# Choosing the per-token 32x32 weights with TensorE in place of masked sums

### Which function is being tuned?

```python
# x (128, 32, 512); itok_B_0_15: 128 ids of 0..15; L0_cond_weights (16, 32, 32)
x = x + einsum('bct,bcd->bdt', x, L0_cond_weights[itok_B_0_15])
x = x + (x @ B[id].T) @ A[id].T                    # rank 16, ids 3..7
x = x + gated MLP 512 -> 1376 -> 512 with rank-16 adapters
x = x + two-layer per-session MLP with gelu, masked by channel and by step
```

### Which lines change?

The host lays the 16 kinds out over the partitions: partition 32j+c holds row c of the kinds j, 4+j, 8+j and 12+j, and the identity's row c, so `w0raw` is 5 x 32 on each partition (80 KB in all; before 272 KB). VectorE adds the identity to every kind (`w0eye`), and ScalarE and VectorE split that into a high and a low part (`w0parts`). `chosen0` compares each partition's 4 kinds with the 16 ids of the core. For a group, VectorE makes four 128x128 0/1 matrices (`w0pick`: the identity's row times the comparison), and four products with them as stationaries and `w0parts` as moving operand (64 columns) sum the chosen rows in a PSUM bank; `w0_sum` adds high and low part, and `w0_plus` is as before. GpSimd picks nothing. x comes in four transfers of 256 KB in place of two of 512 KB, and the gathers of `aguraw` wait for the third. Five warming products come first, and one more between the choice of group 0 and that of group 1.

```diff
-WARM = 7
+WARM = 5
-POOL_PICK = (1, 3)
+KP = P // CH
+KG = NA0 // KP
@@ allocation @@
-        w0raw, w0i = place("w0raw", [P, CH, KINDS], F32), place("w0i", [P, G, P], F32)
-        chosen0, w0sel = place("chosen0", [P, G, KINDS], F32), place("w0sel", [P, G, CH], F32)
+        w0raw, w0i = place("w0raw", [P, KG + 1, CH], F32), place("w0i", [P, G, P], F32)
+        w0eye, w0parts = place("w0eye", [P, KG, CH], F32), place("w0parts", [P, KG, 2, CH], R32)
+        chosen0, w0sel = place("chosen0", [P, KG, NB], F32), place("w0sel", [P, G, CH], F32)
...
-        def pick_w0(engine, g):
-            return engine.tensor_tensor(w0pick[:, g], w0raw[:], chosen0[:, g, :].unsqueeze(1).broadcast_to([P, CH, KINDS]), ALU.mult)
+        def pick_w0(g):
+            return nc.vector.tensor_tensor(
+                w0pick[:, g].rearrange("p k (j c) -> p k j c", c=CH), chosen0[:, :, g * GB:(g + 1) * GB].unsqueeze(3).broadcast_to([P, KG, GB, CH]),
+                w0raw[:, KG, :].unsqueeze(1).unsqueeze(1).broadcast_to([P, KG, GB, CH]), ALU.mult)
+        def taken_w0(g):
+            return (turn[g] if g < 3 else rank)[:, 0:2 * CH]
@@ SyncE @@
-            def load_x(q):
-                sp.dma_start(xraw[:, 2 * q:2 * q + 2, :].rearrange("p g t -> p (g t)"),
-                             x[:, 2 * q * T:(2 * q + 2) * T]).then_inc(d_x[q], 16)
+            def load_x(g):
+                sp.dma_start(xraw[:, g, :], x[:, g * T:(g + 1) * T]).then_inc(d_x[g], 16)
@@ GpSimd @@
-            pool.wait_ge(d_w0, 16)
-            pool.wait_ge(s_chosen0, 1)
-            for g in POOL_PICK:
-                pick_w0(nc.gpsimd, g).then_inc(s_pick_pool, 1)
             pool.wait_ge(s_idx, 1)
-            pool.wait_ge(d_x[1], 16)
+            pool.wait_ge(d_x[2], 16)
@@ ScalarE, ahead of the first x1_high @@
+            act.wait_ge(s_w0eye, 1)
+            copy(w0parts[:, :, 0, :], w0eye[:], s_w0h)
@@ VectorE @@
             def w0_sum(g):
-                dve.wait_ge(s_pick_pool if g in POOL_PICK else s_pick_dve, g // 2 + 1)
-                nc.vector.tensor_reduce(w0sel[:, g, :], w0pick[:, g], axis=mybir.AxisListType.X, op=ALU.add).then_inc(s_summed, 1)
+                dve.wait_ge(s_taken, g + 1)
+                nc.vector.tensor_reduce(w0sel[:, g, :], taken_w0(g).rearrange("p (two d) -> p d two", two=2),
+                                        axis=mybir.AxisListType.X, op=ALU.add).then_inc(s_summed, 1)
...
-            nc.vector.memset(chosen0[:, :, NA0:KINDS], 1.0)
+            dve.wait_ge(d_w0, 16)
+            nc.vector.tensor_tensor(w0eye[:], w0raw[:, 0:KG, :], w0raw[:, KG, :].unsqueeze(1).broadcast_to([P, KG, CH]), ALU.add).then_inc(s_w0eye, 1)
+            dve.wait_ge(s_w0h, 1)
+            low(w0parts[:, :, 1, :], w0eye[:], w0parts[:, :, 0, :], s_w0l)
             dve.wait_ge(d_ids, 16)
-            nc.vector.tensor_tensor(chosen0[:, :, 0:NA0], idt[:, I_C0:I_C0 + G].unsqueeze(2).broadcast_to([P, G, NA0]),
-                                    idt[:, I_KIND:I_KIND + NA0].unsqueeze(1).broadcast_to([P, G, NA0]), ALU.is_equal).then_inc(s_chosen0, 1)
+            nc.vector.tensor_tensor(chosen0[:], idt[:, I_C0:I_C0 + NB].unsqueeze(1).broadcast_to([P, KG, NB]),
+                                    idt[:, I_KIND:I_KIND + KG].unsqueeze(2).broadcast_to([P, KG, NB]), ALU.is_equal).then_inc(s_chosen0, 1)
...
-            indices(idx2, I_C2, Q, I_P2, RK)
-            dve.wait_ge(d_w0, 16)
             dve.wait_ge(s_chosen0, 1)
-            pick_w0(nc.vector, 0).then_inc(s_pick_dve, 1)
+            pick_w0(0).then_inc(s_pick, 1)
+            pick_w0(1).then_inc(s_pick, 1)
             w0_sum(0)
             w0_plus(0)
+            indices(idx2, I_C2, Q, I_P2, RK)
+            pick_w0(2).then_inc(s_pick, 1)
             w0_sum(1)
-            pick_w0(nc.vector, 2).then_inc(s_pick_dve, 1)
             w0_plus(1)
+            pick_w0(3).then_inc(s_pick, 1)
             w0_sum(2)
+            w0_plus(2)
             w0_sum(3)
-            w0_plus(2)
             w0_plus(3)
@@ TensorE @@
+            def take_w0(g):
+                if g == 0:
+                    pe.wait_ge(s_w0l, 1)
+                pe.wait_ge(s_pick, g + 1)
+                for k in range(KG):
+                    last = mm(taken_w0(g), w0pick[:, g, k, :], w0parts[:, k].rearrange("p two d -> p (two d)"), k == 0, k == KG - 1)
+                last.then_inc(s_taken, 1)
             def layer0(g):
-                pe.wait_ge(d_x[q], 16)
+                pe.wait_ge(d_x[g], 16)
...
             for _ in range(WARM):
-                mm(rank[:, 0:QT], tm[:, 0:P], tm[:, 0:QT], True, True)
-            for g in range(G):
-                layer0(g)
+                warm()
+            take_w0(0)
+            warm()
+            take_w0(1)
+            layer0(0)
+            take_w0(2)
+            layer0(1)
+            take_w0(3)
+            layer0(2)
+            layer0(3)
```

More of the change, by code:

```diff
@@ L57 @@
 B3_AT = 3
-I_C0, I_C3, I_C2, I_C1, I_LEN, I_SEQ, I_S, I_P3, I_P2, I_PD, I_CD = 0, 4, 12, 14, 30, 38, 42, 43, 44, 45, 46
+I_C0, I_C3, I_C2, I_C1, I_LEN, I_SEQ, I_S, I_P3, I_P2, I_PD, I_CD = 0, 16, 24, 26, 42, 50, 54, 55, 56, 57, 58
 I_KIND = I_CD + AS
-NI = I_KIND + NA0
+NI = I_KIND + KG
 K_CH, K_AD, K_BLOCK, K_ROWS = 0, 1, 2, 2 + GB
 NK = K_ROWS + P // RK
-KINDS = NA0 + 1
 def width(c):
@@ L82, in build_program @@
     ids = given("ids", [P, NI + NK], I32)
-    w0t = given("w0t", [P, CH * KINDS])
+    w0t = given("w0t", [P, (KG + 1) * CH])
     b1t = given("b1t", [P, KH * P])
@@ L195, in build_program @@
         adraw = at(at_act + ADRAW * 2 * NT * 4)("adraw", [P, AS, FC * AW], F32)
-        w0pick = at(at_act + ADRAW * 2 * NT * 4)("w0pick", [P, G, CH, KINDS], F32)
+        w0pick = at(at_act + ADRAW * 2 * NT * 4)("w0pick", [P, G, KG, P], R32)
         assert AS * FC * AW <= (ARING - ADRAW) * 2 * NT
@@ L255, in build_program @@
         d_ids, d_small, d_b2r = sem("d_ids"), sem("d_small"), sem("d_b2r")
-        d_x, d_w0 = sems("d_x", Q), sem("d_w0")
+        d_x, d_w0 = sems("d_x", G), sem("d_w0")
         d_b1, d_a1 = sem("d_b1"), sem("d_a1")
@@ L265, in build_program @@
         s_chosen0, s_summed = sem("s_chosen0"), sem("s_summed")
-        s_pick_pool, s_pick_dve = sem("s_pick_pool"), sem("s_pick_dve")
+        s_pick = sem("s_pick")
+        s_w0eye, s_w0h, s_w0l, s_taken = sem("s_w0eye"), sem("s_w0h"), sem("s_w0l"), sem("s_taken")
         s_w0i, s_zero, s_x2f = sem("s_w0i"), sem("s_zero"), sem("s_x2f")
@@ L355, in _ @@
         def _(sp):
-            def load_x(q):
-                sp.dma_start(xraw[:, 2 * q:2 * q + 2, :].rearrange("p g t -> p (g t)"),
-                             x[:, 2 * q * T:(2 * q + 2) * T]).then_inc(d_x[q], 16)
-            sp.dma_start(w0raw[:].rearrange("p d k -> p (d k)"), w0t).then_inc(d_w0, 16)
-            load_x(0)
-            load_x(1)
+            def load_x(g):
+                sp.dma_start(xraw[:, g, :], x[:, g * T:(g + 1) * T]).then_inc(d_x[g], 16)
+            sp.dma_start(w0raw[:].rearrange("p k d -> p (k d)"), w0t).then_inc(d_w0, 16)
+            for g in range(G):
+                load_x(g)
             sp.dma_start(b1raw[:], b1t).then_inc(d_b1, 16)
@@ L1137, in _, with warm @@
             pe.wait_ge(s_warm, 1)
+            def warm():
+                mm(rank[:, 0:QT], tm[:, 0:P], tm[:, 0:QT], True, True)
             for _ in range(WARM):
-                mm(rank[:, 0:QT], tm[:, 0:P], tm[:, 0:QT], True, True)
-            for g in range(G):
-                layer0(g)
+                warm()
[8 more added lines that the diff above has]
+            layer0(3)
             layer1_a(0)
@@ L1236, in tables @@
     return {
-        "w0t": c(np.tile(np.concatenate([f("L0_cond_weights").transpose(1, 2, 0), np.eye(CH, dtype=np.float32)[:, :, None]], 2)
-                         .reshape(CH, CH * KINDS), (GB, 1))),
+        "w0t": c(np.concatenate([f("L0_cond_weights").reshape(KG, KP, CH, CH).transpose(1, 2, 0, 3).reshape(P, KG * CH),
+                                 np.tile(np.eye(CH, dtype=np.float32), (KP, 1))], 1)),
         "b1t": c(f("L1_cond_B").reshape(NA1 * RK, KH, P).transpose(2, 1, 0).reshape(P, KH * P)),
@@ L1261, in integers @@
     ids = np.zeros((P, NI + NK), np.int32)
-    ids[:, I_C0:I_C0 + G] = by_group(own("itok_B_0_15"))
+    ids[:, I_C0:I_C0 + NB] = own("itok_B_0_15")[None, :]
     ids[:, I_C3:I_C3 + 2 * G] = by_side(own("itok_B_0_7"))
@@ L1271, in integers @@
     ids[:, I_PD] = p % RK * GB + p // AW
-    ids[:, I_KIND:I_KIND + NA0] = np.arange(NA0)[None, :]
+    ids[:, I_KIND:I_KIND + KG] = np.arange(KG)[None, :] * KP + p[:, None] // CH
     ids[:, I_P3], ids[:, I_P2] = (p % CH) * 2 + (p % SIDE) // CH, p % RK
```

### What does the profiler show before the change?

One profiled execution on the slowest core, in us unless ns is written; L12 is line 12 of the kernel. 1 busy time (PEld: TensorE's weight loads), 2 busy tenths in 40 slices (PEclk: granted clock), 3 DMA queues, 4 the chain that ended last, 5 costly groups with the idle time before them and its releaser, 6 DMA issues.

```text
span 158.9 us, 2616 instructions; the slowest of 8 cores (157.4 to 158.9 us)
## 1 busy us (share of the span) xinstructions
PE 151.8 (96%) x830; PEld 130.0 (82%) x830; DVE 88.8 (56%) x134; ACT 73.4 (46%) x125; POOL 69.5 (44%) x64
## 2 busy tenths in 40 slices
PE   5989999999699999999999999999999999999992
PEld 4679999888588888888888888888887888888961
DVE  1689539643385975508059973060511284869871
ACT  3024794357308446079933430434332112696560
POOL 3648068738897977130296131333323040024311
PEclk9999999999999999999999999999999999999999
DMA  3947949999899745331033022010000000000113
GB/s 87 227 163 264 152 151 264 255 295 355 256 261 311 276 93 173 75 123 62 8 99 99 0 72 93 4 52 0 0 0 2 4 0 0 0 0 4 66 66 132
DMA packets 6796, 18.05 MB, mean 114 GB/s; under 512 B 1232, under 2 KB 1696, under 8 KB 6528
## 3 DMA queue, kind: packets, MB, share of 16 engines
q1 hardware_dynamic: 4944, 11.49, 24.8%
q0 software_dynamic: 1696, 6.37, 13.0%
q10 hardware_dynamic: 144, 0.04, 0.1%
HBM read 16.85 MB, written 1.05 MB: 113 GB/s over the span
## 4 chain that ended last, share of the span: by engine, by line
PE 86%; issue 4%; POOL 3%; DMA 3%; DVE 2%; ACT 0%; DVEq 0%; ACTq 0%; POOLq 0%
PE turn L926 49%; PE xp L926 25%; PE rank L926 9%; DMA idt<-ids 3%; POOL adraw L399 1%; PE turn L935 1%; PE xp L1016 1%; DVE w0sel L696 1%; POOL btl L416 1%; POOL actr L416 1%; DVE w0pick L350 1%; DVE w0i L701 0%; ACT bth L491 0%; DVE fo L899 0%; DVE idx L758 0%
## 5 line engine op out<-in xcount | busy, mean ns | idle before, releaser
L926 PE MATMUL turn<-xth,wgh 128*128 128x512 f32 (+1 forms) x88 | 34.6, 393 | 0.0
L926 PE MATMUL turn<-xth,wgl 128*128 128x512 f32 (+1 forms) x88 | 34.5, 392 | 0.0
L926 PE MATMUL turn<-xtl,wgh 128*128 128x512 f32 (+1 forms) x88 | 34.3, 390 | 0.0
L926 PE MATMUL xp<-wdh,actr 128*128 128x512 f32 (+3 forms) x98 | 28.2, 371 | 1.3 <-POOL actr L416 1.3
L691 DVE TENSOR_TENSOR actf<-turn,sil 128x512 f32<-128x512 f32 (+1 forms) x11 | 7.6, 690 | 36.5 <-PE turn L926 36.5
L416 POOL TENSOR_TENSOR actr<-actf,actr 128x512 fp32r<-128x512 f32 (+1 forms) x11 | 15.0, 1365 | 25.2 <-ACT actr L491 25.1
L416 POOL TENSOR_TENSOR btl<-btraw,bth 128x512 fp32r<-128x512 f32 (+1 forms) x11 | 14.3, 1301 | 23.3 <-ACT bth L491 23.0
L519 ACT ACTIVATE sil<-turn 128x512 f32<-128x512 f32 (+1 forms) x11 | 6.6, 597 | 33.1 <-PE turn L926 33.1
L926 PEld LDWEIGHTS xp<-wdh,actr 128*128 128x128 f32 (+1 forms) x98 | 17.3, 189 | 4.2 <-issue 1.5
L673 DVE TENSOR_TENSOR wgl<-wgraw,wgh 128x1024 fp32r<-128x1024 f32 (+1 forms) x11 | 15.4, 1399 | 8.5 <-ACT wgh L491 8.5
L926 PEld LDWEIGHTS turn<-xtl,wgh 128*128 128x128 f32 (+1 forms) x88 | 16.3, 185 | 3.8
(11 more groups left out here) (155 smaller groups left out, 278.2 us busy)
## 6 DMA issues: line engine op xcount, KB each, us to landing
wgraw<-wgu_t SPq DMA_DIRECT2D x10, 512.0 KB, 6.1
wdraw<-wd_t SPq DMA_DIRECT2D x10, 256.0 KB, 4.2
xraw<-x SPq DMA_DIRECT2D x2, 512.0 KB, 7.1
out<-fo SPq DMA_DIRECT2D x3, 256.0 KB, 2.1
wgraw<-wgu_t SPq DMA_DIRECT2D x1, 384.0 KB, 3.5
w0raw<-w0t SPq DMA_DIRECT2D x1, 272.0 KB, 3.8
b1raw<-b1t SPq DMA_DIRECT2D x1, 256.0 KB, 7.8
a1raw<-a1t SPq DMA_DIRECT2D x1, 256.0 KB, 8.0
```

Source lines behind the costliest of these rows:

```text
L926: return nc.tensor.matmul(dst, stat, mov, start=start, stop=stop, skip_group_check=True)
```

### How fast was the old version?

| what | value |
|---|---|
| median of 3 runs | 160.39 us (160.29 to 161.69) |
| the profiled execution, its own time | 160.48 us |
| its span on the slowest core | 158.9 us (cores: 157.4 to 158.9) |
| TensorE (PE) matmul busy | 151.8 us (96%) |
| VectorE (DVE) busy | 88.8 us (56%) |
| ScalarE (ACT) busy | 73.4 us (46%) |
| GpSimd (POOL) busy | 69.5 us (44%) |
| share of PE in the chain that ended last | 86% |

### What did the forecast say?

VectorE's last w0i, then 2.02 us of products, bound layer 0; TensorE hardly waits from about 11 us. With w0i at about 11.3 us, layer 0 ends near 12.5, not 13.0: 0.5 off 160.4 gives 159.9 us (159.2 to 160.9, 8 in 10).

### Faster or slower?

Change in run time: +0.39%.

The changed kernel takes 1.0039 times the time of the kernel before, with a 95% interval of 1.0022 to 1.0057: slower by 0.4%, or 0.6 us, where 0.5 us less had been forecast. The profiled execution took 161.21 us, with a span of 159.7 us on its slowest core.

A forecast was written before the change was run, and what follows sets the result against it.

The forecast's parts named there:

- The gain should pass undiminished to the end: 0.5 us.: After layer 0, where TensorE hardly waits from about 11 us: the 0.5 us gained carries through, 160.4 to 159.9 us.
- from 13.0 to 12.5 us: End of layer 0: TensorE does group 2 while VectorE makes group 3, ending near 12.5 us in place of 13.0 us.
- partly fill waits: TensorE's four small selecting products, about 0.4 us each, were claimed to go partly into its waits.
- The last w0i "at about 11.3 us": VectorE's chain ahead of layer 0's last products: w0i of group 3 ready at about 11.3 us, group 2's at 10.5 us.
- expected from 6.1 us: Start of VectorE's forecast chain to the last w0i: 0.2 + 2.9 + 0.8 + 1.1 + 0.15 us from there, less than 5.4 us with hops.
- The costs of the picks: On VectorE before layer 0: all four picks, about 0.73 us each, added to the path.
- of the sums: On VectorE before layer 0: four sums of 64 elements at about 0.2 us each, replacing four of 0.71 us.
- x by groups lands before it is wanted.: Loading of x for layer 0: the transfers by group arrive before TensorE needs them; no size given.
- The adapter gather starts earlier: GpSimd's adapter gather: an earlier start, with no gain counted because TensorE did not wait for it.
- The rival that was named: Five warming products end near 6.1 us; layers 0 and 1 run half rate some 2 us: 161.5 us; no separate chance.

### Why was the prediction wrong?

The prediction was 159.9 us (159.2 to 160.9), a gain of 0.5 us; the change lost 0.4% (1.0022 to 1.0057), 0.6 us.

**The main cause of the measured time.** TensorE's semaphore updates arrive up to 2.7 us after the products they stand for, on the cores of one die, while GpSimd issues gathers beside layers 0 and 1, and the changed kernel is hurt by it where the kernel before is hardly hurt. A semaphore update is the signal by which the next engine learns that a product is done, so a late one holds that engine up. With the last two gathers of this stretch (those of `bta`) held back until 15.5 to 17 us the changed kernel's cores went from 159.47 to 158.44 us on one chip, where the same edit left the kernel before where it was (158.27 and 158.45 us). On another chip it brought them to 158.34 us, where the kernel before had 158.26 us and the changed kernel with x in two transfers 158.83 us. The kernel's time is that of the slowest of eight cores, so a delay that strikes single cores counts in full: in the 40 of the changed kernel's 46 runs in which no core was granted less than 0.98 of its clock, 23 of 160 core spans on cores 4 to 7 reached 160 us, and in all 46 runs none of 184 on cores 0 to 3. In ten of these 40 runs one or two cores took 161.3 to 164.5 us; the ratio of 1.0039 counts none of the ten, so it shows less than the whole loss. The pair of runs with the gathers held back was not made beside the 42 runs from which that ratio comes, so how its 0.6 us divide between late updates and the smaller loss told below is not shown; where it was made, 1.0112 became 1.0026.

**"The gain should pass undiminished to the end: 0.5 us."** This is the step that failed first, for there was next to no gain to pass on: layer 0 ends at 12.70 us as the mean of eight cores, against 12.74 us before. Two terms of the forecast, from 13.0 to 12.5 us, were wrong. The 13.0 us was the end on one core of the kernel before, the one with the longest span, and 0.27 us later than the mean. And it was taken that VectorE's last w0i alone sets the end of layer 0 and that the selecting products "partly fill waits". They filled the waits that TensorE had had inside layer 0, and left none; from there on TensorE's own work sets the end. Two selections and a warming product (0.54 + 0.51 + 0.36 us on core 5) lie ahead of layer 0, and two more selections (0.37 us each) inside it, in a run of TensorE's work from its first warming product at 1.86 us to the end of layer 0 in which the trace shows no idle stretch on any core (by the starts of single products w0i still holds it up once by 0.16 us and once by 0.07 us). Layer 0, with products of 1.0 us a group, used to start at 7.6 to 8.6 us and now starts at 7.4 to 8.1 us, 0.2 us earlier in the mean; from there it takes 4.85 us, with the selections in it, where it took 4.71 us with the waits. The size of a selection was right (0.4 us forecast, 0.37 us measured at the full clock); its place was wrong. That fewer selections, or shorter ones, would bring the end forward is read from these traces; no run tried it.

**The last w0i "at about 11.3 us".** It came at 11.45 us on core 5 and 11.42 us in the mean, but two errors cancelled in it. VectorE's comparison was expected from 6.1 us and started at 4.29 us, 1.8 us earlier, since w0raw, with 80 KB, had landed at 3.2 us and the ids at 3.4 us (4.9 and 5.1 us in the profile before). VectorE then lost the lead again by waiting for TensorE, 1.2 us before its first sum and 0.7 us before its last. The costs of the picks (0.73 us forecast, 0.69 us measured) and of the sums (0.2 and 0.22 us) held. Two rows were misread on the way, without weight for the sum: the w0i that ended at 10.85 us was that of group 2, and that of group 3 ended at 11.04 us; and the 0.92 us for a pick beside GpSimd is the mean of a stretched one (1.10 us) and the undisturbed one.

**"x by groups lands before it is wanted."** This held: TensorE waits nowhere for x after the change, where it waited 0.3 to 1.1 us on seven cores before. "The adapter gather starts earlier" did not: the first gather began at 9.8 to 11.0 us, and at 10.0 to 10.8 us before. Nor is the form of the transfers to blame for the loss: x in four transfers in the kernel before gave 158.08 us on cores that had 158.26 us, and x in two transfers in the changed kernel left it at 158.83 us.

**The rival that was named.** It was that TensorE's faster rate comes late for the shortened warming, with 161.5 us. With five products and one in between that happens on none of the eight cores of the profiled execution. But it is near: without the one in between layer 0 ran at half the pace on one of the four compared cores, to 16.0 us, and that core's span was 161.4 us. (The mean of the four rose to 159.32 us, but another of them was as slow, 161.8 us, behind an update 1.9 us late.) What the rival missed is the fall of the clock further on: where a late update left TensorE idle for 1.6 us after layer 0 of the changed kernel, the granted clock was 0.50 from 18 to 20 us and 0.55 to 21.5 us, and the core ended at 162.0 us.

**A loss in a place that the change does not touch.** In all kernels with the change, held-back gathers or not, one of the last two gathers of the down adapter takes 1.35 us or more on most cores, against 0.95 to 1.14 us on most cores without it, and TensorE mostly waits 0.8 to 0.9 us for the low part of `actr` (the gated activations) behind them, against 0.5 to 0.6 us. That is up to 0.3 us of the loss on a core. That GpSimd's stream had become two instructions shorter is not the reason: with two put back, the gather still took 1.35 us or more on six of eight cores.

**What stays open.** Why the late updates strike the changed kernel harder. In the profiled executions it is on the last update of layer 0 that they differ: on the cores of the struck die ScalarE started on it more than 0.05 us late on 15 of the 28 cores traced with the change, and on none of the 12 without. Whether the selecting products, whose updates make eight groups with an update of their own where there were four, have a part in this was not tried. Nor was it shown what in a gather holds TensorE's updates back, or what lengthened the gather of the down adapter.

### What carries over to other kernels?

Before work is moved to an engine in order to fill its waits, put it into that engine's own order of work and add up the whole run of it: waits that lie ahead of a needed result are filled by it only if the result was waiting for someone else. Look at the idle time between the end of a product and the start of the operation that waits for it on every core, not only on the slowest, since a delay that strikes one core in eight sets the kernel's time. Where GpSimd gathers lie beside a chain of short steps between TensorE and the others, try moving those gathers behind it; here that took 1.0 us off the changed kernel's cores and nothing off the kernel before.

### What did the runs show of the hardware?

- TensorE's semaphore updates arrive 0.01 to 0.02 us after the end of the product nearly always, but on the four cores of one die (4 to 7 in the profiled execution and on the first chip of the experiments, 0 to 3 on the second) up to 2.7 us late while gathers are being issued or shortly after. Updates of VectorE are on time: on core 5 the update of `xtl`, due in the same stretch, came 0.01 us after its end. In many of the late cases the update arrives 1.9 to 2.1 us after the last gather ahead of it has started: gather at 14.91 us and update at 16.96 us, 13.88 and 16.02 us, 14.22 and 16.14 us, 12.89 and 14.96 us; others come sooner.
- A granted clock of 1.00 in the windows does not say that TensorE runs at its full pace early on: on the core whose layer 0 took 2.05 us a group the windows read 1.00 from 8 to 16 us, but the trace's first record of the clock there is at 14.85 us, with 1.00, and the products are 0.21 us apart up to 14.9 us and 0.11 us from there on. Ahead of the first record the pace has to be read from the products.
- Four selecting products with 64 moving columns take 0.37 us at the full pace, and 0.54 us ahead of it.
- Four transfers of 256 KB for x are no worse than two of 512 KB for the kernel's time (158.08 and 158.26 us).
